# Joining the end of a graph stage, the attention tables and the edge indices in one program

## What was changed

The tables stage disappears: its work follows the update of the nodes inside `block_gcn`, by groups of four columns, with ScalarE applying the normalization. The attention vectors are folded into eight more columns of `w_gat` early in the stage, so one product gives `h`, `a_src` and `a_dst`. The edge indices are loaded, split and turned in the same program. `keep_warm` adds matmuls of zeros to TensorE, there and in the router. The store of the normalized nodes (`store_rows`) moves into the middle of the edge loop's line loads. The loop makes the low one-hots block by block, joins two operations of the logits, drops a copy, and lets TensorE add the own edges at the start. The last block's payload is made in two halves, and the arithmetic behind the sum is shorter. The diff, cut:

```diff
+def keep_warm(pe, c, ps, count):
+    for _ in range(count):
+        pe.matmul(ps[:], c.zeros_b[:], c.zeros_b[:].unsqueeze(1).broadcast_to([128, 4, 128]), start=True, stop=True)
...
 # block_gcn, ScalarE
-                for j in range(J):
-                    act.activation(xl[:, j, :], c.x[:, j, :], ACT.Identity, ...).then_inc(xl_ready, 1)
+                normed(0, AHEAD)
                 act.wait_ge(spa_in, 1)
                 act.activation(spa[:], hd_rest[:], ACT.Sigmoid).then_inc(spa_ready, 1)
+                for g in range(groups + 2):
+                    normed(AHEAD + 4 * g, AHEAD + 4 * g + 4)
+                    if g < groups:
+                        norm.root(act, g)
+                    if 1 <= g <= groups:
+                        norm.apply(act, c.xl, c.x, g - 1)
+                    if g >= 2:
+                        copy_group(act, c, ps_turn, turn_free, turned, g - 2)
 # block_gcn, TensorE
                 to_nodes(2)
+                ids.tensor(pe, c, parts)
+                keep_warm(pe, c, ps_warm, 12)
...
+                for g in range(groups):
+                    turn_group(pe, c, ps_turn, norm.xl_ready, turn_free, turned, g)
+                    keep_warm(pe, c, ps_warm, 3)
+                    if g:
+                        product(g - 1)
+                product(groups - 1)
 # block_gcn, VectorE
+                ids.split(v, link)
                 to_nodes(2)
...
+                ids.keep(v, parts)
                 v.wait_ge(spa_ready, 1)
-                v.wait_ge(xl_ready, J)
...
+                for g in range(groups):
+                    update(g)
+                    norm.begin(v, link, c.x, g)
+                    if g:
+                        norm.turn_over(v, link, g - 1)
+                norm.turn_over(v, link, groups - 1)
+                v.wait_ge(h_summed, HALF // 4)
+                keep_h(0)
+                v.wait_ge(h_summed, groups)
+                link(keep_h(1))
+                v.sem_inc(h_table_ready, 1)
...
 # block_gat_edges, SyncE and GpSimd
+                with sp.Fori(1, B2 // 4) as b:
+                    for s in range(2):
+                        load(b, s)
+                c.wts.store_rows(sp, c)
+                with sp.Fori(B2 // 4, B2 // 2) as b:
+                    for s in range(2):
+                        load(b, s)
                 c.wts.load(sp, io)
...
-                pool.wait_ge(s_["src_ready"], 1)
 # block_gat_edges, TensorE and VectorE
+                pe.matmul(ps_sum[:, 0:J * HF], c.ident[0:P, 0:P], own_rows.rearrange("p j f -> p (j f)"), start=True, ...)
...
-                link(v.tensor_tensor(lo_hot[:], spread(dst_lo[:], 2, [Q2, T2, J]), ..., ALU.is_equal))
+                def low(i, slot):
+                    v.tensor_tensor(lo_hot[:, slot, :, :], spread(dst_lo[:, some(i * G2, G2)], 2, [Q2, G2, J]), ...)
...
+                scale_rows(last, s, slot)
+                lay_out(last, s, slot, 0, G2 // 2)
+                lay_out(last, s, slot, G2 // 2, G2)
...
 # block_router, TensorE
+                keep_warm(pe, c, ps_warm, 16)
                 turn_group(pe, c, ps_turn, norm.xl_ready, turn_free, turned, 0)
...
                 for g in range(1, len(NODE_GROUPS)):
                     turn_group(pe, c, ps_turn, norm.xl_ready, turn_free, turned, g)
+                    keep_warm(pe, c, ps_warm, 3)
                     product(g - 1)
```

More of the change, by code:

```diff
@@ L32 @@
 HF = HX + HEADS
+HW = HF + HEADS
+HALF = 16
+AHEAD = 12
 E2 = 32768
@@ L166, in __init__ @@
         self.rstd = m.sb("norm_rstd", [P, J])
-        self.var_ready, self.std_ready, self.xl_ready = (m.sem(n) for n in ("var_ready", "std_ready", "xl_ready"))
+        self.shift = m.sb("norm_shift", [P, J])
+        self.var_ready, self.std_ready, self.rstd_ready, self.xl_ready = (
+            m.sem("norm_" + n) for n in ("var_ready", "std_ready", "rstd_ready", "xl_ready"))
     def begin(self, v, link, x, g):
@@ L184, in root, with turn_over, apply @@
         act.activation(self.std[:, j0:j1], self.var[:, j0:j1], ACT.Sqrt).then_inc(self.std_ready, 1)
+    def turn_over(self, v, link, g):
+        j0, j1 = NODE_GROUPS[g]
+        v.wait_ge(self.std_ready, g + 1)
+        link(v.reciprocal(self.rstd[:, j0:j1], self.std[:, j0:j1]))
+        v.scalar_tensor_tensor(self.shift[:, j0:j1], self.mv[:, j0:j1, 0], -1.0, self.rstd[:, j0:j1],
+                               ALU.mult, ALU.mult).then_inc(self.rstd_ready, 1)
+    def apply(self, act, xl, x, g):
+        j0, j1 = NODE_GROUPS[g]
+        act.wait_ge(self.rstd_ready, g + 1)
+        for j in range(j0, j1):
+            act.activation(xl[:, j, :], x[:, j, :], ACT.Identity, bias=self.shift[:, j:j + 1],
+                           scale=self.rstd[:, j:j + 1]).then_inc(self.xl_ready, 1)
     def end(self, v, link, xl, x, g):
@@ L272, in _, with __init__, scratch, sync @@
                 link(v.memset(c.zeros_b[:], 0.0))
-def block_gcn(nc, c, io):
+class EdgeIds:
+    def __init__(self, m):
+        self.src_i = m.sb("ids_src_i", [Q2, T2], I32)
+        self.dst_hi = m.sb("ids_dst_hi", [Q2, T2])
+        self.dst_lo = m.sb("ids_dst_lo", [Q2, T2], BF16)
+        self.ids_in, self.rows_ready, self.hi_ready, self.hi_out, self.turned = (
+            m.sem("ids_" + n) for n in ("in", "rows_ready", "hi_ready", "hi_out", "turned"))
+    def scratch(self, m):
+        self.rows_i = m.sb("rows_i2", [R2, 2, C2, Q2], I32)
+        self.rows_f = m.sb("rows_f2", [R2, 2, C2, Q2])
+        self.rows_hi = m.sb("rows_hi2", [R2, C2, Q2])
+        self.rows_lo = m.sb("rows_lo2", [R2, C2, Q2])
+        self.rows_hi_b = m.sb("rows_hi_b2", [R2, C2, Q2], BF16)
+    def sync(self, sp, c, io):
+        for i in range(2):
+            sp.dma_start(self.rows_i[:, i, :, :], io["L0_ffn_edge_index"][i].rearrange("(c r q) -> r c q", r=R2, q=Q2)).then_inc(self.ids_in, 16)
+        sp.wait_ge(self.hi_ready, 1)
+        sp.dma_start(c.hi_line_dram2.rearrange("(c r q) -> r c q", r=R2, q=Q2), self.rows_hi_b[:]).then_inc(self.hi_out, 16)
+    def tensor(self, pe, c, banks):
+        pe.wait_ge(self.rows_ready, 1)
+        for rows, bank in zip((self.rows_f[:, 0, :, :], self.rows_hi, self.rows_lo), banks):
+            for b in range(C2):
+                ins = pe.transpose(bank[:, b * R2:(b + 1) * R2], rows[:, b, :], c.ident[:])
+        ins.then_inc(self.turned, 1)
+    def split(self, v, link):
+        v.wait_ge(self.ids_in, 32)
+        link(v.tensor_copy(self.rows_f[:], self.rows_i[:]))
+        link(v.tensor_scalar(self.rows_hi[:], self.rows_f[:, 1, :, :], -float(J // 2), 1.0 / J, ALU.add, ALU.mult))
+        link(v.tensor_scalar(self.rows_hi[:], self.rows_hi[:], ROUND, -ROUND, ALU.add, ALU.add))
+        v.scalar_tensor_tensor(self.rows_lo[:], self.rows_hi[:], -float(J), self.rows_f[:, 1, :, :], ALU.mult, ALU.add).then_inc(self.rows_ready, 1)
+        v.tensor_copy(self.rows_hi_b[:], self.rows_hi[:]).then_inc(self.hi_ready, 1)
+    def keep(self, v, banks):
+        v.wait_ge(self.turned, 1)
+        for to, bank in zip((self.src_i, self.dst_hi, self.dst_lo), banks):
+            v.tensor_copy(to[:], bank[:, 0:T2])
@@ L278, in block_gcn @@
+def block_gcn(nc, c, io, keep, of_weights):
     with ExitStack() as ctx:
-        m = Memory(nc, ctx, "gcn_")
+        m = Memory(nc, keep, "gcn_")
+        local = Memory(nc, ctx, "gcn_")
         tab = c.tables
+        w_gat = m.sb("w_gat", [128, K, HW])
+        att = m.sb("att", [128, 2, HX])
+        w_att = m.sb("w_att", [128, K, HX])
         last_f = m.sb("last_f", [LP, 4])
@@ L326, in block_gcn @@
         last_i = m.sb("last_i", [1, 2, EP - E1], I32)
-        looked = [m.ps(f"looked{i}", [128, 512]) for i in range(4)]
-        parts = [m.ps(f"parts{i}", [128, 512]) for i in range(3)]
-        ps_gate = m.ps("ps_gate", [128, 512])
+        looked = [local.ps(f"looked{i}", [128, 512]) for i in range(4)]
+        parts = [local.ps(f"parts{i}", [128, 512]) for i in range(3)]
+        ps_gate = local.ps("ps_gate", [128, 512])
+        ps_h, ps_turn, ps_warm = looked[0:2], looked[2:4], ps_gate
+        w_in, turned, turn_free = m.sem("w_in"), m.sem("turned"), m.sem("turn_free")
+        h_summed, h_table_ready, h_table_out = m.sem("h_summed"), m.sem("h_table_ready"), m.sem("h_table_out")
+        most_in, most_out = m.sem("most_in"), m.sem("most_out")
         gcn_in, gate_in = m.sem("gcn_in"), m.sem("gate_in")
@@ L378, in block_gcn @@
             by_fifth = found[0:P, 0:P // J, :]
-        xl = m.sb("xl", [P, J, D])
-        grown = m.sb("grown", [P, J, D])
+        c.xl = Memory(nc, keep).sb("xl_nodes", [P, J, D])
+        ids = c.ids = EdgeIds(m)
+        c.wts = ExpertWeights(nc, of_weights, "L0_ffn", NE0)
+        ids.scratch(local)
+        norm = NodeNorm(local)
+        xl = local.sb("xl", [P, J, D])
+        c.xt = local.sb("xt", [128, K, N])
+        grown = local.sb("grown", [P, 2, 4, D])
+        groups = len(NODE_GROUPS)
         with nc.Block() as block:
@@ L390, in _ @@
```

(150 more changed lines are left out.)

123 lines of the change are left out of this document (42 added, 81 removed).

## The computation

```python
spa = sigmoid(segment_sum(msg, dst, N) + gcn_b)
x = x + (xn * spa + xn + xn * gate)            # xn = layernorm(x)
h = (layernorm(x) @ W_gat).reshape(M, HEADS, NUM_EXPERTS)     # 4 heads, 4 experts
a_src = (h * att_src).sum(-1); a_dst = (h * att_dst).sum(-1)
e = leaky_relu(a_src[src] + a_dst[dst], 0.2)   # 32768 edges and one own edge per node
ee = exp(e - bound)                            # the kernel takes a bound for the maximum
agg = segment_sum(h[src] * ee, dst) / segment_sum(ee, dst) + b_gat
scores = layernorm(agg, gamma, beta).reshape(M, HEADS, NUM_EXPERTS).mean(1)
```

## Where the time went without the edit

| what | us |
| --- | --- |
| median of 3 runs (lowest, highest) | 1801.83 (1800.67, 1803.96) |
| the profiled execution's own time | 1806.92 |
| its span in the profile | 1805.1 |
| GpSimd busy, all of the span | 918.5 |
| VectorE busy | 1274.6 |
| TensorE matmul busy | 1229.9 |

### Its profile

The page is one execution under the profiler, slowest core; times in us unless marked ns, Lnnn a source line. Parts: engine busy times, 40 slices in busy tenths (PEclk is TensorE's granted clock), DMA queues, the critical chain, the costliest instruction groups (busy, mean ns, idle before and its releaser), DMA issues. The chain is left out here.

```text
span 1805.1 us, 28891 instructions
## 1 busy us (share of the span) xinstructions
PE 1229.9 (68%) x8119; PEld 897.4 (50%) x8120; DVE 1274.6 (71%) x2909; ACT 335.9 (19%) x775; POOL 918.5 (51%) x914
## 2 busy tenths in 40 slices
PE   2574618888888299994444766666666646799990
PEld 0374614444443199884333333434334326799990
DVE  6987559999988667775646887666666675544444
ACT  1202200000000044441210111111111112244440
POOL 2000057777774056662048777777777710355540
PEclk9655559999998699997675998777777765799995
DMA  5061222111122034446369543344334426122227
GB/s 134 1 235 49 72 47 36 31 34 34 34 59 84 20 114 135 132 135 173 117 201 356 130 108 107 106 107 107 106 107 107 107 89 221 42 70 71 71 64 222
DMA packets 81807, 188.49 MB, mean 104 GB/s; under 512 B 20770, under 2 KB 38824, under 8 KB 81056
## 3 DMA queue, kind: packets, MB, share of 16 engines
q0 software_dynamic: 38960, 86.81, 18.7%
q1 hardware_dynamic: 42756, 100.68, 17.8%
HBM read 156.44 MB, written 31.39 MB: 104 GB/s over the span
## 5 line engine op out<-in xcount | busy, mean ns | idle before, releaser
L1685 POOL DMA_INDIRECT windows_ring<-z_table,tables_src_i x415 | 404.5, 975 | 175.1 <-issue 124.2
L1709 PE MATMUL windows_part<-windows_ring,windows_prob 128*125 128x257 f32 x830 | 316.8, 520 | 164.9 <-DVE windows_acc L1802 149.9
L1709 PEld LDWEIGHTS windows_part<-windows_ring,windows_prob 128*125 128x125 f32 x830 | 184.1, 249 | 297.3 <-issue 270.8
L914 POOL DMA_INDIRECT gat_edges_ring<-h_table,gat_edges_src_i x256 | 250.0, 977 | 88.0 <-issue 77.7
L956 PE MATMUL gat_edges_ps_sum<-gat_edges_payload,gat_edges_hi_hot 128*125 128x500 f32 x512 | 242.7, 631 | 58.8 <-DVE gat_edges_payload L1035 58.7
L1347 PEld LDWEIGHTS L_ffn_ps_h<-L_ffn_xs_t,L_ffn_w_now 128*128 128x128 f32 x1728 | 212.5, 196 | 17.7 <-issue 7.1
L1347 PE MATMUL L_ffn_ps_h<-L_ffn_xs_t,L_ffn_w_now 128*128 128x128 f32 x1728 | 217.4, 281 | 5.5 <-DVE L_ffn_xs_t L1417 3.6
L1308 POOL DMA_INDIRECT L_ffn_xs<-x_rows,L_ffn_from_i x108 | 122.0, 1129 | 184.7 <-DVE L_ffn_to_i L1160 152.4
L1357 PE MATMUL L_ffn_ps_y<-L_ffn_w_all,L_ffn_hidden_s 128*128 x864 | 204.3, 380 | 0.0
L1319 POOL DMA_INDIRECT y_rows<-L_ffn_y,L_ffn_to_i x108 | 126.3, 1169 | 148.4 <-DVE L_ffn_y L1429 148.4
L1802 DVE TENSOR_TENSOR windows_acc<-windows_part,windows_acc 125x257 f32 x415 | 176.8, 426 | 19.6 <-issue 3.7
(11 more groups left out here) (403 smaller groups left out, 1460.1 us busy)
## 6 DMA issues: line engine op xcount, KB each, us to landing
windows_dst_line<-dst_line_dram SPq DMA_DIRECT2D x24, 576.0 KB, 6.2
gcn_hi_line<-hi_line_dram SPq DMA_DIRECT2D x26, 512.0 KB, 4.4
L_ffn_attr<-in_edge_attr_dram SPq DMA_DIRECT2D x50, 250.0 KB
L_ffn_w_all<-in_L_ffn_W_dram SPq DMA_DIRECT2D x24, 512.0 KB
gat_edges_hi_line<-hi_line_dram SPq DMA_DIRECT2D x32, 250.0 KB
windows_ring<-z_table,tables_src_i POOLq DMA_INDIRECT x415, 2.8
L_ffn_y_back<-y_rows SPq DMA_DIRECT2D x10, 560.0 KB
gat_edges_ring<-h_table,gat_edges_src_i POOLq DMA_INDIRECT x256, 2.4
```

What stands on the lines that cost most here:

```text
L914: pool.indirect_dma_start(ring[:, slot, u, :], None, c.h_table, at).then_inc(gathered[slot], 16)
L1685: pool.indirect_dma_start(ring[:, s, u, :], None, c.z_table, at).then_inc(gathered[s], 16)
L1709: ins = pe.matmul(part[bank][:, 0:D + 1], prob[:, half, u, :], ring[:, s, u, 0:D + 1], start=True, stop=True)
```

## A guess before measuring

Between 160 and 570 us a chain up to the first gather, then GpSimd's gathers, were taken as the path. Front 23, tail 6, router 3, less 2 for the store: 30 us, from 1801.8 to 1772, between 1756 and 1790.

## Timing with the edit

The kernel now needs 2.7% less time.

The changed kernel takes 1753.17 us (median of 4 runs, 1752.68 to 1753.84) against 1801.44 before: 48.3 us less, ratio 0.973, 95% interval 0.9713 to 0.9747. The spans of the two profiled executions differ by 53.4 us (1805.1 and 1751.7). Some 5 us of that are the profiled execution of before itself: it took 1806.92, above every run of the median, and its windows stage (the windowed attention), which the change leaves alone, took 530.1 us from first to last gather against 523.1 to 525.8 in the changed kernel and the six kernels of the experiments.

A forecast was written before the change was run, and what follows sets the result against it.

The forecast's parts named there:

- the largest term: Ahead of the first edge gather: gathers start near 210, 27 us earlier, weighed to 23 us for doubt about TensorE.
- the router's gain: Router: gains about 5 us with a raised clock, loses as much without; counted as 3 us.
- 27 with a raised clock: Path to the first gather: warming matmuls lift the clock, TensorE stays below VectorE, and gathers start 27 us earlier.
- 13 without: Path to the first gather: clock not lifted, TensorE adds about 1.3 us a group, front gains only some 13 us.
- The change leaves the gathers alone: Edge gathers: 256 issues take 250 us plus 77.7 us between them, about 1.28 us each, unchanged.
- The tail: From the last payload's start to the sum's first use, 14.4 us, and the arithmetic: 6 us saved in all.
- the 4 forecast: End of the edge stage: the shorter arithmetic saves about 4 us.
- its halves were to save 2: Last block's payload to the sum's first use: making it in halves saves about 2 us.
- The store of the normalized nodes in the loop: Edge loop's line loads: the store may hold up one or two blocks, VectorE can catch up; 2 us charged.
- The prediction's way to the other side: Half clock in both places, stored rows stall the loop over 20 us, router loses 8: 1808 us; slower by over 0.2%: 0.04.

The follow-up runs named there:

- all four parts undone: Changed kernel without zero matmuls in router and tables, with low one-hots made at once from SBUF and indices prepared in the edge stage: 1779.89 us, 0.9871 of before.

## Review

### Why the prediction was too small

The prediction said 1772 us, 30 less than before; it is 1753.2, 48.3 less, below the range of 1756 to 1790. The direction and the largest term, an earlier start of the edge gathers, were right. Measured on the two traces, 18.8 us were missing from the sum, and two steps make two thirds of it: the gathers' own time was taken as unchanged (6.5 us, put at nothing), and the router's gain was put at 3 us where 9.1 were measured. The rest is 2.3 behind the gathers, 2 for a store, and 1.9 ahead of the gathers.

**The main cause of the gain: the path to the first gather is 24.9 us shorter.** The first gather starts at 212.78 instead of 237.71, and from there the gathers set the pace. Joining the node update, its statistics and the tables by groups of four columns carries about half, 12.3 us: with the matmuls of zeros ("the zeros"), the early indices and the one-hots by block all undone, the last products still come at 211.0 instead of 223.3. Preparing the indices in the first stage gives 6.2 us (moved back, the first gather comes 12.3 us behind the products instead of 6.1). The zeros in the tables give 4.3 between two traces (without them the products come at 211.0 instead of 206.7), but this varies: over all traces they gave 0.9 to 5.0 us, the least where the clock stayed at 0.50 from 184 to 200. The last 2.2 us lie between products and first gather (12.2 us with all four parts undone, 14.4 before), and no run takes them apart.

The prediction had 23 us for this stretch, weighed between 27 with a raised clock and 13 without. That it came close is partly luck, since neither case came true as told. VectorE was done with update and statistics at 197.2, as forecast (197), but the products came at 206.7 and not at 203: TensorE was busy without a break from 184 to 200, at half clock from 184 to about 194 and at full clock only behind that.

**"The change leaves the gathers alone": this step failed.** The prediction took 256 gather issues at their mean, 977 ns, as a steady price. The mean hid one issue of 6.76 us among issues of 0.94. Its place, 240.44 to 247.2, lies beside VectorE's 6.82 us operation, 239.57 to 246.4, that made all low one-hots. With that operation put back alone, one issue takes 7.45 us and first to last gather pass 325.8 us instead of 320.3; with its second input in PSUM, equally long, no issue takes over 1.19 and they pass 319.5. The changed kernel makes the one-hots by block and reads the row from PSUM as well, so the split by itself is not shown to help. In all, 5.5 to 6.5 us of the gain lie inside the gathers. The Trainium skill, page "GPSIMD Engine Reference", section "8. Key points", says that GpSimd shares its SBUF interfaces with VectorE and contends with its instructions that are in a 2-port performance mode or have two SBUF inputs; this case's traces agree on the second, 7.45 us against 0.94.

**The router's gain was counted as 3 us, between 5 won and 5 lost; it is 9.1.** The mechanism, a raised clock, was right, the size not: no row of that stage was taken for the estimate. Before, it ran at clock 0.50 with TensorE busy 27.79 of 28 us, so TensorE alone was its path. With the zeros the clock is 0.97 and VectorE waits 7.18 us at the end instead of 11.18. With the router's zeros alone taken out, the stage takes 38.3 us again instead of 29.3, and the kernel 1766.0. The Trainium skill, page "TensorE: Matmul & The Clock Gate", part 1, tells of a gate that halves the clock depending on how busy TensorE has been; the two levels agree with 0.50 and 0.97 here, but the 28 us at 0.50 show an engine that is busy in the records and still at half. What in the zeros lifts the clock, no run here tells.

**The tail was counted as 6 us; it is 8.3.** 4.6 come between the last gather and the sum's first use, 3.7 behind it from the shorter arithmetic. The 3.7 agree with the 4 forecast; of the 4.6, 3.0 lie behind the start of the last payload, where its halves were to save 2. The other 1.6 lie ahead of it, where the order of the last two blocks is new. No run takes these apart.

**The store of the normalized nodes in the loop was charged 2 us; no cost of it shows in the trace.** No run puts it back alone. VectorE's waits after, from 200 to 600 us (total, times, longest), have one wait for a line load (the loads among which the store was put), and that is the first of the stage:

```profile
DVE gat_edges_logit L1083 <- DMA gat_edges_ring<-h_table,gcn_ids_src_i: 36.1, 20, 4.3
...
DVE gat_edges_hi_hot_t L1060 <- DMA gat_edges_hi_line<-hi_line_dram: 2.9, 1, 2.9
```

VectorE waits longer for gathers than before (36.1 us against 24.3): the cheaper blocks save nothing in the loop, whose pace is GpSimd's.

The terms as measured are then 24.9 us ahead of the gathers, 6.5 in them, 8.3 behind them and 9.1 in the router: 48.8, near the 48.3 of the medians. The other 4.6 of the 53.4 between the spans are as much as the windows stage of the profiled execution before took longer (530.1 us against 525.5). The two stretches with the expert layers took 323.4 us instead of 321.0 and 285.8 instead of 288.2, which cancels; they took 319.9 to 322.9 and 286.6 to 289.4 in the six kernels of the experiments.

The prediction's way to the other side, a clock that stays at half in both places with the zeros in, happened in no run. Without the tables' zeros the median is 5.8 us higher, without the router's 12.8, and with all four parts undone the kernel takes 1779.9: still well below 1801.

### What to carry to other kernels

Before taking an engine's mean as a fixed price, look at its longest instruction and at what another engine does beside it. Where a long VectorE operation with both inputs in SBUF holds a gather up, try reading one input from PSUM: here that took the stall away at the same length. When one engine paces a long loop, the gain is in how early that loop starts: pull the preparation of its indices into the stage ahead. A stage in which TensorE is busy throughout at half clock is worth a try with a few added matmuls of zeros, if its other engines would allow a faster pace.

### What the runs showed of the hardware

- A VectorE operation of 6.82 us with both inputs in SBUF held one gather issue of GpSimd for 6.74 to 7.45 us (three kernels), each time until 0.8 us behind the operation's end; with one input in PSUM the issues beside it took 0.94.
- TensorE ran 26 to 28 us on end at a granted clock of 0.50 while busy in 99% or more of the stretch. Sixteen zero matmuls of 128x512 in the router, 4.94 us, and three in each group went with a stretch at 0.97.
- After twelve zero matmuls in the tables the clock was 0.84 from 163 to 168 and at 0.50 from 168 to 176, when TensorE was busy for 0.86 of 8 us. Without any zeros it was 0.79 and 0.50 in the same stretches, so in these two traces the twelve ahead changed little. The three in each group went with a clock of 0.80 from 192 to 200 and 1.00 from 200 to 208, against 0.50 in both without them.
